# A graph network's filter layer: three comparison tables of VectorE in float32 in place of bfloat16

## The chip, the cores and the metric

One core of one Trainium2 chip runs the whole program. The metric is the device time of one execution in microseconds (us), median of several runs.

## The reference, cut to what matters

```python
def _L0_gnn_ref(x, f_ij, rcut_ij, pairlist, ...):
    h = x @ w_in + b_in                                  # 12500 x 64
    Wij = ssp(f_ij @ w_f1 + b_f1) @ w_f2 + b_f2          # 412500 edges x 64
    Wij = Wij * rcut_ij[:, None]
    idx_i, idx_j = (pairlist[0], pairlist[1])            # src, dst; dst is sorted
    x_ij = h[idx_j] * Wij
    agg = jax.ops.segment_sum(x_ij, idx_i, num_segments=n_atoms)
    return ssp(agg @ w_o1 + b_o1) @ w_o2 + b_o2

x = _layernorm(x + _L0_gnn_ref(...))
x = _layernorm(x + _L1_gnn_ref(...))                     # a graph convolution, not touched
```

## The kernel before

The filter layer goes through the 412500 edges in 403 groups of 1024 (128 partitions, 8 edges each). For each group TensorE, ScalarE and VectorE make the messages, split in three bfloat16 parts. VectorE also gives every edge a rank in the bucket of its source (98 buckets of 128 nodes): `hot` compares a table of bucket numbers (`digit`) with the edges' buckets, TensorE turns the counts into prefixes, and the products `hot` x prefix are reduced to ranks. GpSimd then writes the rows of a group to `msg_tab` with 8 indirect DMAs, at places made from the ranks. From group 201 on, bucket after bucket is read back while the groups go on (a "segment" of 13, 8 or 10 tiles beside nearly every group): `seg_low` holds the low digits of its rows, `seg_hot` compares a table of node numbers with them, and TensorE sums with `seg_hot` as weights. The buffers of rows are two, so ScalarE fills one only when the scatters of two groups before have landed; each engine takes its work in program order.

Of the kernel before, what the change touches and what calls it, by code (L numbers as in the profile page):

```python
# [27 lines left out]
BF16 = mybir.dt.bfloat16  # L28
I32 = mybir.dt.int32
U32 = mybir.dt.uint32  # L30
# [8 lines left out]
J = 8  # L39
# [39 lines left out]
NBK = HI  # L79
# [7 lines left out]
SEG = 13  # L87
# [748 lines left out]
def filter_layer(nc, m, io):  # L836

    sems = filter_stages(nc, m, io)
    nc.clear_and_free_semaphores(sems)
    nc.all_engine_barrier()  # L840


def filter_stages(nc, m, io):
# [4 lines left out]
    ps, work = m.ps, m.work  # L848

    def slots(at, width, n=2):  # L850
        return [work[:, at + width * s:at + width * s + width] for s in range(n)]
# [12 lines left out]
    far = work[:, 9728:10240].bitcast(BF16)  # L864
    tile_hot = m.spare[:, 0:NBK]
    prod = work[:, 10240:10240 + NBK * J].rearrange("p (h j) -> p h j", j=J)
    digit = work[:, 11024:11024 + NBK * J // 2].bitcast(BF16).rearrange("p (h j) -> p h j", j=J)
    lower = work[:, 11416:11544]
    sidx = [v.bitcast(U32) for v in slots(11544, J)]
    rank = slots(11560, J)  # L870
    count = slots(11576, 1)
    degrow = m.arena[0:1, :]

    seg = [m.xs_wide[:, SEG * MROW // 2 * t:SEG * MROW // 2 * (t + 1)].bitcast(BF16).rearrange("p (r c) -> p r c", c=MROW)
           for t in range(2)]
    seg_hot = m.xs_wide[:, 2522:2522 + P * SEG // 2].bitcast(BF16)
    seg_low = m.xs_wide[:, 3354:3362].bitcast(BF16)
    seg_small = m.xs_wide[:, 3362:3362 + F]
    seg_agg = [m.xs_wide[:, 3426 + F * t:3426 + F * t + F] for t in range(2)]
    node_early = m.xs_wide[:, 3554:3554 + P * BT // 2].bitcast(BF16).rearrange("p (n r) -> p n r", r=BT)  # L880
# [2144 lines left out]
```

## Time and profile before

| | before |
|---|---|
| median of 3 runs | 6959.72 us (6949.71 to 6959.81) |
| the profiled execution, its own time | 6958.35 us |
| its span in the trace | 6956.6 us |
| VectorE busy | 5305.0 us (76%) |
| GpSimd busy | 4915.4 us (71%) |
| TensorE busy, matmuls | 5689.5 us (82%) |
| ScalarE busy | 3557.0 us (51%) |

Busy shares are averages over all stages. The filter layer's groups run from about 0.2 ms to 4.4 ms of the span; the rest is the node update, the graph layer and the final norms. An instruction's duration includes the time in which the next one of its engine may already have begun, so sums of durations are a little larger than the time they fill.

### The profile page before, as it was taken

How to read it: one execution, taken by the hardware profiler on the slowest of the kernel's cores; microseconds unless marked ns; L12 is line 12 of the kernel's file. 1: busy time of each engine (PE TensorE's matmuls, PEld its weight loads, DVE VectorE, ACT ScalarE, POOL GpSimd, SP SyncE). 2: the span in 40 equal slices, each digit the busy share in tenths (PEclk: the TensorE clock that was granted, in tenths of full speed). 3: DMA queues.
4: the chain of work that ended last, by engine and by line, in shares of the span. 5: the costliest groups of instructions: out<-in, count | busy, mean ns of one | idle time of the engine just before them, and what ended most of it. 6: DMA issues, size and time to landing. Idle time of an engine off the chain costs nothing. (4 is left out here: it accounts for less than half of the span.)

```text
span 6956.6 us, 153293 instructions
## 1 busy us (share of the span) xinstructions
PE 5689.5 (82%) x42491; PEld 4106.8 (59%) x42491; DVE 5305.0 (76%) x14341; ACT 3557.0 (51%) x5610; POOL 4915.4 (71%) x5024
## 2 busy tenths in 40 slices
PE   7777778777788777777777777686999999999995
PEld 6555555555555555555555555575666666666664
DVE  7777777767777888888888888665777777777776
ACT  2555555555555555555555555343444444444444
POOL 3577777777777777777777777534777777777775
PEclk6666665666656788888777788797999999999997
DMA  4222222122121344443333343576222222222224
GB/s 132 79 86 84 86 86 83 56 57 57 56 57 57 114 122 119 121 121 114 95 98 104 108 118 114 187 261 190 77 75 75 75 74 75 76 75 75 75 75 136
DMA packets 520801, 683.26 MB, mean 98 GB/s; under 512 B 240863, under 2 KB 386319, under 8 KB 519282
## 3 DMA queue, kind: packets, MB, share of 16 engines
q1 hardware_dynamic: 307436, 347.66, 17.6%
q0 software_dynamic: 176768, 311.96, 15.1%
q10 hardware_dynamic: 36340, 21.10, 1.1%
q14 instruction: 204, 1.66, 0.1%
q8 instruction: 53, 0.87, 0.1%
HBM read 447.99 MB, written 232.24 MB: 98 GB/s over the span
## 5 line engine op out<-in xcount | busy, mean ns | idle before, releaser
L1604 POOL DMA_INDIRECT msg_tab<-big x3224 | 3175.8, 985 | 1066.3 <-issue 1047.8
L2386 POOL DMA_INDIRECT big<-y_parts,big x1520 | 1488.4, 979 | 551.8 <-issue 493.3
L2471 ACT CAST big<-ps 128x980 bf16<-128x980 f32 x852 | 830.7, 975 | 1136.2 <-PE ps L2415 1128.4
L2524 DVE TENSOR_SCALAR big<-big,dstF 128x441 bf16<-128x441 f16 (+1 forms) x3408 | 1033.2, 335 | 307.6 <-PE ps L2415 305.3
L2430 PE MATMUL ps<-big 128*128 128x384 bf16 x6958 | 1266.7, 325 | 0.0
L1324 ACT CAST big<-ps 128x512 bf16<-128x512 f32 x403 | 236.0, 586 | 1553.9 <-DMA msg_tab<-big 1548.1
L2430 PEld LDWEIGHTS ps<-big 128*128 128x128 bf16 x6958 | 620.1, 97 | 366.3
L1132 PE MATMUL ps<-big 2*128 2x512 bf16 x806 | 324.8, 493 | 581.6 <-ACT big L1308 581.5
L1140 PE MATMUL ps<-big 128*128 128x128 f32 x3224 | 693.1, 384 | 9.3 <-DVE big L1383 1.6
L1140 PEld LDWEIGHTS ps<-big 128*128 128x128 f32 x3224 | 625.4, 288 | 20.0 <-ACT big L1319 17.0
L1419 DVE TENSOR_REDUCE big<-big 128x8 f32<-128x784 f32 x403 | 628.2, 1559 | 0.0
L1159 PE MATMUL ps<-big 128*128 128x128 f32 x3224 | 591.6, 340 | 0.0
L1423 DVE TENSOR_TENSOR ps<-ps,big 128x512 f32<-128x512 f32 x403 | 281.8, 699 | 402.2 <-ACT big L1324 397.5
L1150 PEld LDWEIGHTS ps<-big 128*128 128x128 bf16 x9672 | 438.3, 117 | 249.5 <-issue 247.0
L1159 PEld LDWEIGHTS ps<-big 128*128 128x128 f32 x3224 | 500.6, 237 | 122.9 <-issue 122.9
L1404 DVE TENSOR_TENSOR ps<-ps,big 128x512 f32<-128x512 f32 x403 | 281.8, 699 | 343.8 <-PE ps L1150 339.0
L2523 DVE TENSOR_SCALAR big<-big,srcF 128x128 bf16<-128x128 f16 x1704 | 446.1, 262 | 113.9 <-PE ps L2415 108.0
L1150 PE MATMUL ps<-big 128*128 128x64 bf16 x9672 | 496.3, 223 | 0.0
L1132 PEld LDWEIGHTS ps<-big 2*128 2x128 bf16 x806 | 47.0, 98 | 703.8 <-ACT big L1308 702.5
L1174 PE MATMUL ps<-big 128*128 128x98 f32 x806 | 237.2, 386 | 269.9 <-DVE big L1415 268.1
L1312 ACT ACTIVATE big<-big 128x1024 bf16<-128x1024 bf16 x403 | 425.9, 1057 | 45.2
L1308 ACT ACTIVATE big<-ps,big 128x1024 bf16<-128x1024 f32 x403 | 441.1, 1095 | 0.0
(294 smaller groups left out, 10764.4 us busy)
## 6 DMA issues: line engine op xcount, KB each, us to landing
big<-msg_tab SPq DMA_DIRECT2D x158, 630.5 KB, 5.2
big<-in_edge_attr SPq DMA_DIRECT2D x403, 128.0 KB
msg_tab<-big POOLq DMA_INDIRECT x3224
big<-msg_tab SPq DMA_DIRECT2D x61, 485.0 KB, 4.5
msg_tab<-big SPq DMA_DIRECT2D x97, 291.0 KB
big<-msg_tab SPq DMA_DIRECT2D x36, 727.5 KB, 7.3
big<-y_parts,big POOLq DMA_INDIRECT x1520
big<-h_parts SPq DMA_DIRECT2D x403, 48.0 KB
```

The source lines that it names most:

```text
L1140: mm = pe.matmul(ps_hid[:, P * q:P * q + P], m.w1_s[:, q % 2, :], attrT[:, P * (q // 2):P * (q // 2) + P], start=True, stop=True)
L1150: mm = pe.matmul(ps_row[:, F * j:F * j + F], pick[s][:, P * j:P * j + P], hwin[s][:, F * n:F * n + F], start=(n == 0), stop=(n == 2))
L1159: mm = pe.matmul(ps_filt[:, P * q:P * q + P], hid[s][:, P * q:P * q + P], m.w2_s[:, :], start=False, stop=(q == J // 2 - 1), skip_group_ch ...
L1308: nc.scalar.activation(far, ps_dst, ACT.Abs, bias=m.negwin[:, bass.ds(g, 1)]).then_inc(far_done, 1)
L1312: nc.scalar.activation(pick[s], far, ACT.Relu, bias=1.0, scale=-1.0, accum_out=count[s]).then_inc(pick_done, 1)
L1419: nc.vector.tensor_reduce(rank[s], prod.rearrange("p h j -> p j h"), AX.X, ALU.add).then_inc(rank_done, 1)
L1604: nc.gpsimd.indirect_dma_start(out=m.msg_tab[:, :], out_offset=bass.IndirectOffsetOnAxis(ap=sidx[s][:, j:j + 1], axis=0), in_=row[s][:, j, ...
L2386: nc.gpsimd.indirect_dma_start(out=m.grow[s][:, 3 * D * j:3 * D * j + 3 * D], out_offset=None, in_=m.y_parts[:, :], in_offset=bass.Indirec ...
L2430: mm = pe.matmul(ps_rows, m.cnt[h][:, a, :], m.y_part[:, HALF * h + a, :], start=(h == 0 and a == 0), stop=(h == 1 and a == HALF - 1))
L2471: nc.scalar.copy(m.cnt[h][:, :, SLOTS * i:SLOTS * i + SLOTS].rearrange("p h (a w) -> p h a w", a=2), ps_cnt[i % 2][:, :, 0:SIDE * HALF].re ...
L2523: nc.vector.tensor_scalar(hot_lo(i, t), m.iota_half[:, 0:P], m.srcF[:, bass.ds(at, 1)], None, ALU.is_equal)
L2524: last = nc.vector.tensor_scalar(hot_cols(i, t), m.iota_half[:, 0:width_m[t]], 512.0 * h, m.dstF[:, bass.ds(at, 1)], ALU.add, ALU.is_equal)
```

## The change

`digit` and `seg_low` become float32. `hot` and `seg_hot`, which are written, and the other operand of each comparison (`m.hi16`, `node_early`) stay bfloat16. The other lines only give the buffers new places in the same memory.

```diff
@@ filter_stages
-    digit = work[:, 11024:11024 + NBK * J // 2].bitcast(BF16).rearrange("p (h j) -> p h j", j=J)
-    lower = work[:, 11416:11544]
-    sidx = [v.bitcast(U32) for v in slots(11544, J)]
-    rank = slots(11560, J)
-    count = slots(11576, 1)
+    digit = work[:, 11024:11024 + NBK * J].rearrange("p (h j) -> p h j", j=J)
+    lower = work[:, 7664:7792]
+    sidx = [v.bitcast(U32) for v in slots(7792, J)]
+    rank = slots(7808, J)
+    count = slots(7824, 1)
...
-    seg_low = m.xs_wide[:, 3354:3362].bitcast(BF16)
+    seg_low = work[:, 7840:7840 + SEG]
```

The two comparisons that read them, whose text is the same before and after:

```python
nc.vector.tensor_tensor(hot, digit, m.hi16[...].unsqueeze(1).to_broadcast([P, NBK, J]), ALU.is_equal)
nc.vector.tensor_copy(seg_low[:, 0:n], seg[s][:, 0:n, 3 * F])
nc.vector.tensor_tensor(seg_hot[...], node_early[:, :, 0:n],
                        seg_low[:, 0:n].unsqueeze(1).to_broadcast([P, P, n]), ALU.is_equal)
```

## Rows read from the trace of the kernel before

**Rows 1.** Stretches without and with segments; POOL's count is its indirect DMAs

```profile
core 0: us, PE busy (x) PEld busy (x) DVE busy (x) ACT busy (x) POOL busy (x), PEclk, DMA share, GB/s
1000.00:2000.00 1000.00, 777.53 (x4946) 543.42 (x4945) 708.67 (x1163) 580.70 (x970) 752.78 (x776) 0.65 0.22 62
...
2300.00:3000.00 700.00, 523.37 (x4277) 408.48 (x4276) 611.19 (x1131) 399.11 (x663) 530.07 (x532) 0.82 0.41 119
```

**Rows 2.** VectorE's groups by shape, 1000 to 5000 us

```profile
L1415 DVE TENSOR_TENSOR big<-big,ps 128x784 f32<-128x784 bf16 x326 | 312.7, 959 | 0.0
...
L1407 DVE TENSOR_TENSOR big<-big 128x784 bf16<-128x784 bf16 x326 | 181.4, 557 | 0.0
L1462 DVE TENSOR_TENSOR big<-big 128x1664 bf16<-128x1664 bf16 x130 | 142.3, 1095 | 4.5
```

**Rows 3.** Timeline of one group with a segment

```profile
2708.63 0.70 DVE L1423 TENSOR_TENSOR ps<-ps,big 128x512 f32<-128x512 f32 x1 [3.16 <-ACT big L1324]
...
2713.63 1.64 POOL L1604 DMA_INDIRECT msg_tab<-big  x1 [0.30 <-issue]
...
2719.30 0.70 DVE L1423 TENSOR_TENSOR ps<-ps,big 128x512 f32<-128x512 f32 x1
```

## The prediction

> In the filter layer GpSimd's scatters set the pace. Without segments 776 of them fill 1000 us, 10.31 us a group of eight, and VectorE is busy 7.3 us of that; with segments a group takes 10.53 us (532 in 700 us) and VectorE is busy 9.2 us of it [rows 1].
>
> The change takes the fast rate from the two comparisons. At 557 ns for 784 elements and 1095 ns for 1664 they run at nearly two elements a cycle; the product of the same 784 elements, which has a float32 operand, takes 959 ns [rows 2]. I expect a comparison with one float32 operand to run like that product: 0.40 us more for the rank in each of 403 groups, and, scaled by the product's time per element, about 0.8 us more for a segment of 13 tiles, 0.5 to 0.65 us for 8 or 10.
>
> The roughly 209 groups without a segment hide 0.40 us in 3 us of idle time. With a segment of 13 tiles VectorE needs between the 9.2 us that it is busy and the 10.67 us between two of its message products, the second of which waited for nothing [rows 1, 3]. With 1.2 us on top that is 10.4 to 11.9 us. I take 11.3: VectorE becomes the bound and 130 groups take 0.8 us longer, 100 us; the 64 with 8 or 10 tiles add some 15 us. The groups without a segment may give back about 5 us.
>
> The strongest way to the other side: the scatter that starts while the segment's comparison runs takes 1.64 us instead of the usual 0.97 [rows 1, 3], so the all-bfloat16 comparison seems to hold GpSimd up. If the slower form doesn't, and VectorE's idle time swallows the rest, GpSimd wins back about 0.25 us in each of 194 groups and a little elsewhere, and the kernel ends at 6905 us.
>
> I predict 7070 us, with 7010 to 7150 us as the range. The chance of faster by over 0.2% is 0.12, of within 0.2% 0.08, of slower by over 0.2% 0.80.

## The result, and the profile after

| | before | after |
|---|---|---|
| median | 6955.37 us of 4 runs (6949.71 to 6959.81) | 7101.93 us of 4 runs (7098.07 to 7102.69) |
| the profiled execution, its span | 6956.6 us | 7100.3 us |
| GpSimd's scatters, 3224 of them, mean | 985 ns | 1031 ns |

The ratio after to before is 1.0206, 95% interval 1.0194 to 1.0218: 147 us slower.

VectorE's groups after the change, by shape, between 1000 and 5000 us (busy us, mean ns of one, then the idle time before them and what ended it):

```profile
L1411 DVE TENSOR_REDUCE big<-big 128x98 f32<-128x784 bf16 x327 | 317.1, 970 | 11.2
L1407 DVE TENSOR_TENSOR big<-big 128x784 bf16<-128x784 f32 x327 | 315.4, 964 | 0.0
L1415 DVE TENSOR_TENSOR big<-big,ps 128x784 f32<-128x784 bf16 x327 | 313.8, 960 | 0.0
L1462 DVE TENSOR_TENSOR big<-big 128x1664 bf16<-128x1664 bf16 x130 | 246.0, 1892 | 4.5
...
L1462 DVE TENSOR_TENSOR big<-big 128x1024 bf16<-128x1024 bf16 x36 | 44.1, 1225 | 1.2
...
L1462 DVE TENSOR_TENSOR big<-big 128x1280 bf16<-128x1280 bf16 x28 | 41.8, 1493 | 1.0
```

The same comparison in the trace of the kernel before, with 8 and with 10 tiles:

```profile
L1462 DVE TENSOR_TENSOR big<-big 128x1024 bf16<-128x1024 bf16 x36 | 25.0, 693 | 1.2
...
L1462 DVE TENSOR_TENSOR big<-big 128x1280 bf16<-128x1280 bf16 x28 | 23.1, 826 | 1.0
```

These answer to [rows 2]. The rank's comparison (L1407) went from 557 to 964 ns and now costs as much as the product that always had a float32 operand (L1415). The segment's (L1462) went from 1095 to 1892 ns with 13 tiles, from 826 to 1493 with 10 and from 693 to 1225 with 8. The profile prints the type of the first input alone, so L1462 still reads bf16 although its second input is float32; only its time tells. The Trainium skill, "VectorE: DVE Perf Modes", section "The perf-mode tier table", puts a tensor_tensor with 16-bit operands at twice the rate of one with float32; the trace agrees, with 0.52 ns an element between the comparisons over 8 and 10 tiles before the change and 1.05 ns after it, and shows that one float32 operand of the two is enough to lose the faster rate.

The stretches of [rows 1] after the change; POOL's count is its scatters, eight a group:

```profile
1000.00:2000.00 1000.00, 784.21 (x4901) 547.92 (x4901) 744.03 (x1154) 576.18 (x960) 754.66 (x769) 0.61 0.22 62
...
2300.00:3000.00 700.00, 536.61 (x3926) 418.32 (x3925) 637.03 (x1046) 372.49 (x617) 543.26 (x494) 0.74 0.37 112
```

Without segments a group takes 10.40 us (8 x 1000 / 769), where it took 10.31; beside segments 11.34 us (8 x 700 / 494), where it took 10.53.

One group beside a segment after the change, VectorE and GpSimd from its timeline:

```profile
2701.21 0.27 DVE L1441 TENSOR_TENSOR arena<-arena,ps 1x128 f32 x1 [0.63 <-issue]
...
2701.52 0.70 DVE L1423 TENSOR_TENSOR ps<-ps,big 128x512 f32<-128x512 f32 x1
...
2704.16 0.97 POOL L1604 DMA_INDIRECT msg_tab<-big  x1 [0.30 <-DVE big L1435]
...
2705.43 0.97 POOL L1604 DMA_INDIRECT msg_tab<-big  x1 [0.30 <-issue]
...
2706.03 1.89 DVE L1462 TENSOR_TENSOR big<-big 128x1664 bf16<-128x1664 bf16 x1
...
2706.70 2.07 POOL L1604 DMA_INDIRECT msg_tab<-big  x1 [0.30 <-issue]
...
2709.07 0.97 POOL L1604 DMA_INDIRECT msg_tab<-big  x1 [0.30 <-issue]
...
2712.51 0.28 DVE L1441 TENSOR_TENSOR arena<-arena,ps 1x128 f32 x1 [0.73 <-issue]
...
2712.82 0.70 DVE L1423 TENSOR_TENSOR ps<-ps,big 128x512 f32<-128x512 f32 x1
...
2715.45 0.97 POOL L1604 DMA_INDIRECT msg_tab<-big  x1 [0.30 <-DVE big L1435]
```

Two things are to be seen, against [rows 3]. L1423 takes the high part from the message and leaves its remainder; it runs once a group, and VectorE goes from one to the next in 11.30 us and waits for no other engine. (The prediction calls L1423 the message product; that is L1404. For the length of a group it makes no difference.) VectorE's only gap is the 0.63 to 0.73 us in which the degrees' base is loaded into a register. And the scatter that starts at 2706.70, while the segment's comparison runs, takes 2.07 us, so that GpSimd's eight scatters fill the same time: 2704.16 to 2715.45 is 11.29 us. Two limits lie on top of each other, and this trace alone can't tell which of them sets the pace.

The table gives the time of a group for every kernel of this study, worked out from the timelines: the time between the remainders (L1423) over a stretch of groups, divided by their number. "Held" is what scatters took over 0.98 us, and "waits" are VectorE's waits ahead of L1423 and L1404, both for a group of the first 13-tile stretch (groups 202 to 298).

| kernel | no segment | 13 tiles, first | 8 tiles | 10 tiles | 13 tiles, late | held | waits |
|---|---|---|---|---|---|---|---|
| before | 10.32 | 10.57 | 10.48 | 10.50 | 10.65 | 0.25 | 0.51 |
| after | 10.42 | 11.34 | 10.85 | 11.01 | 11.39 | 1.02 | 0.07 |
| rank's table alone float32 | 10.40 | 10.75 | 10.68 | 10.56 | 10.81 | 0.44 | 0.28 |
| segments' table alone float32 | 10.32 | 11.04 | 10.49 | 10.66 | 11.02 | 0.73 | 0.20 |
| before, with reductions added | 10.33 | 11.09 | 10.64 | 10.77 | 11.14 | 0.39 | 0.01 |
| after, low digits in PSUM | 10.39 | 11.23 | 10.71 | 10.92 | 11.25 | 0.18 | 0.01 |
| after, VectorE relieved | 10.41 | 11.52 | 10.77 | 11.04 | 11.49 | 1.18 | 1.00 |
| after, both | 10.36 | 10.61 | 10.47 | 10.36 | 10.63 | 0.31 | 0.09 |

In the run with reductions the remainder is L1429 in place of L1423.

With 209 groups without a segment, 97 and 33 with 13 tiles, 36 with 8 and 28 with 10, the line "after" less the line "before" gives 21 + 75 + 13 + 14 + 24 = 147 us: all of the loss lies in the filter layer.

The first stretch of 13 tiles can be read as two limits. GpSimd needs about 10.30 us for eight scatters (10.32 less the 0.02 us of hold in groups without a segment) and what they are held: 10.55 us before the change, 11.32 after it. VectorE needs the group's time less its waits: 10.06 us before, 11.27 after. In six of the eight lines GpSimd's sum gives the measured time within 0.04 us; in the other two, with reductions added and with the low digits in PSUM, it gives 10.69 and 10.48 us, and VectorE, which waits 0.01 us, sets the pace.

### The profile page after: what moved, and what is told of

Same layout as the page of the kernel before. It is cut to its first block and busy times, and to the rows that moved or that the text cites. A ratio compares the mean times of both kernels' runs of the same rounds, so it can differ in the third digit from the quotient of the medians.

```text
span 7100.3 us, 153293 instructions
## 1 busy us (share of the span) xinstructions
PE 5870.0 (83%) x42491; PEld 4240.1 (60%) x42491; DVE 5612.2 (79%) x14341; ACT 3562.2 (50%) x5610; POOL 5071.9 (71%) x5024
## 5 line engine op out<-in xcount | busy, mean ns | idle before, releaser
L1604 POOL DMA_INDIRECT msg_tab<-big x3224 | 3324.9, 1031 | 1066.0 <-issue 1015.0
L1132 PE MATMUL ps<-big 2*128 2x512 bf16 x806 | 342.4, 517 | 484.4 <-ACT big L1308 482.3
L1140 PE MATMUL ps<-big 128*128 128x128 f32 x3224 | 733.1, 401 | 5.7 <-DVE big L1383 1.8
L1140 PEld LDWEIGHTS ps<-big 128*128 128x128 f32 x3224 | 664.3, 304 | 12.7 <-ACT big L1319 9.3
L1159 PE MATMUL ps<-big 128*128 128x128 f32 x3224 | 620.7, 352 | 0.0
L1159 PEld LDWEIGHTS ps<-big 128*128 128x128 f32 x3224 | 526.2, 248 | 128.1 <-issue 128.1
L1404 DVE TENSOR_TENSOR ps<-ps,big 128x512 f32<-128x512 f32 x403 | 281.8, 699 | 336.3 <-PE ps L1150 330.1
L1423 DVE TENSOR_TENSOR ps<-ps,big 128x512 f32<-128x512 f32 x403 | 281.9, 699 | 246.1 <-ACT big L1324 239.2
L1182 PE MATMUL ps<-big 128*128 128x192 bf16 x2258 | 389.6, 358 | 64.8 <-DVE big L1462 64.5
```

What stands on the lines that cost most here:

```text
L1140: mm = pe.matmul(ps_hid[:, P * q:P * q + P], m.w1_s[:, q % 2, :], attrT[:, P * (q // 2):P * (q // 2) + P], start=True, stop=True)
L1159: mm = pe.matmul(ps_filt[:, P * q:P * q + P], hid[s][:, P * q:P * q + P], m.w2_s[:, :], start=False, stop=(q == J // 2 - 1), skip_group_ch ...
L1604: nc.gpsimd.indirect_dma_start(out=m.msg_tab[:, :], out_offset=bass.IndirectOffsetOnAxis(ap=sidx[s][:, j:j + 1], axis=0), in_=row[s][:, j, ...
```

## The experiments

The first four ran on one chip beside the kernel before (6963.41 us there, median of 7), the last two on another (6958.53 us, median of 13).

### One table at a time

Of the change, only the rank's table is kept:

```diff
-    seg_low = work[:, 7840:7840 + SEG]
+    seg_low = m.xs_wide[:, 3354:3362].bitcast(BF16)
```

> Only the rank's table is float32; the segments' comparison is all bfloat16 again. Theory A (VectorE's own serial time is the bound beside segments): groups without a segment take 10.42 us as after the change; beside segments of 13 tiles the 0.41 us come on top of a serial time of about 10.1 us, so they take about 10.7 us. In all about 6955 + 20 + 30 = 7005 us. Theory B (the float32 comparison holds GpSimd's scatters up for as long as it runs, and that sets the pace): the rank's comparison holds a scatter up by about 0.1 us a group without segments, and 0.25 us by the segment's comparison stays as before: about 6990 us. Both forecast clearly less than half of the 147 us of the full change.

Measured: 7002.92 us, ratio 1.0055 (1.0038 to 1.0072), 40 us over the kernel before beside it. The interval, 26 to 50 us, holds what both theories forecast, so the time doesn't part them.

Of the change, only the segments' table is kept:

```diff
-    digit = work[:, 11024:11024 + NBK * J].rearrange("p (h j) -> p h j", j=J)
+    digit = work[:, 11024:11024 + NBK * J // 2].bitcast(BF16).rearrange("p (h j) -> p h j", j=J)
```

> Only the segments' table is float32; the rank's comparison is all bfloat16 again. Theory A (VectorE's serial time): groups without a segment go back to 10.32 us; beside 13 tiles VectorE needs 10.1 + 0.8 = 10.9 us, so those groups take about 10.95 us in place of 10.57; with 8 tiles nearly nothing, with 10 about 0.1 us. In all about 6955 + 55 = 7010 us. Theory B (GpSimd held up): a scatter is held for up to 1.1 us beside every segment of 13 tiles, as after the change, so those groups take about 11.3 us and the kernel about 7070 us.

Measured: 7025.26 us, ratio 1.0087 (1.0070 to 1.0104). The two halves alone cost 0.55% and 0.87%, together 2.06%: more than their sum, as when slack is used up once. Where only the segments' table is float32, groups without a segment are back at 10.32 us, so their loss after the change comes from the rank's comparison. The 13-tile groups took 11.04 us, between the two theories' 10.95 and 11.3, and the kernel lost 62 us, near theory A's 55 and outside the interval for theory B's 115. But VectorE waited 0.28 and 0.20 us a group in these two runs, and GpSimd's 10.30 us with the hold of 0.44 and 0.73 us gives 10.74 and 11.03 us: here held scatters set the pace, held for less time than theory B supposed.

### VectorE busy for longer, the comparisons unchanged

```diff
@@ the kernel before, in dve_windows
                 nc.vector.tensor_tensor(hot, digit, ..., ALU.is_equal).then_inc(hot_done, 1)
+                busy(7840, 328)
...
+            filler = work[:, 11024:11416].bitcast(BF16)
+
+            def busy(at, n):
+                nc.vector.tensor_reduce(work[:, at:at + 1], filler[:, 0:n], AX.X, ALU.add)
...
                 nc.vector.tensor_tensor(seg_hot[...], ..., ALU.is_equal).then_inc(seg_hots, 1)
+                busy(7841, {SEG: 700, 8: 448, 10: 572}[n])
```

> The kernel before, with both comparisons all bfloat16, and a reduction of a constant table behind each of them on VectorE, whose result nobody uses: about 0.41 us behind the rank's, and 0.8, 0.65 or 0.5 us behind the segment's with 13, 10 or 8 tiles. A reduction has one tensor operand. Theory A (VectorE's serial time): groups beside 13 tiles take 11.3 us as after the change; those without segments stay at 10.32 us, since their 10.42 us after the change come from held scatters; in all about 7080 us. Theory B (what counts is how long scatters are held up, not how long VectorE is busy): all groups stay where they were, about 6960 us.

Measured: 7039.59 us, ratio 1.0110 (1.0093 to 1.0127). VectorE and GpSimd in two groups of its timeline (L1417 is the added reduction, L1468 the segment's comparison, L1429 the message's remainder, L1441 the places; `lower`, `sidx`, `rank` and `count` lie where the change puts them):

```profile
2703.89 1.09 DVE L1468 TENSOR_TENSOR big<-big 128x1664 bf16<-128x1664 bf16 x1
2704.91 0.87 DVE L1417 TENSOR_REDUCE big<-big 128x1 f32<-128x700 bf16 x1
...
2710.42 0.70 DVE L1429 TENSOR_TENSOR ps<-ps,big 128x512 f32<-128x512 f32 x1
...
2721.58 0.70 DVE L1429 TENSOR_TENSOR ps<-ps,big 128x512 f32<-128x512 f32 x1
```

```profile
2703.86 0.97 POOL L1611 DMA_INDIRECT msg_tab<-big  x1 [0.31 <-issue]
...
2713.63 0.97 POOL L1611 DMA_INDIRECT msg_tab<-big  x1 [1.16 <-DVE big L1441]
```

Longer VectorE time alone is enough to slow the 13-tile groups to 11.09 us: GpSimd now waits for the places (1.16 us in the group shown), and scatters are held 0.39 us a group, not much more than the 0.25 us before. With that hold GpSimd alone would need 10.69 us. That refutes theory B as the only cause. The groups without a segment stayed at 10.33 us although VectorE is busy 0.3 us longer in each: there VectorE's time costs nothing. The expected 7080 us were missed because a reduction behind the rank's comparison hides the wait for that comparison's result, so the two fillers lengthened VectorE's part of a group by about 1.1 us, not 1.2, and the 13-tile groups stopped short of 11.3; those with 8 and 10 tiles lost 0.16 and 0.27 us, less than the 0.37 and 0.51 us after the change.

### The comparison as slow, but with one tensor in SBUF

```diff
@@ the changed kernel
-    seg_low = work[:, 7840:7840 + SEG]
+    seg_low = ps[:, 4, 128:128 + SEG]
...
+                dve.wait_ge(total_made, SEG_FROM[phase] + k + 2)
                 nc.vector.tensor_copy(seg_low[:, 0:n], seg[s][:, 0:n, 3 * F]).then_inc(seg_lows, 1)
```

> The changed kernel, with the segment's low digits in PSUM in place of SBUF: the comparison is as slow (I expect 1.88 us for 13 tiles), but has only one tensor operand in SBUF. Theory B (the comparison with two tensors in SBUF holds GpSimd's scatter, 2.07 us in place of 0.97, and that sets the pace): no scatter is held any more by it, groups beside segments fall from 11.34 to 10.5 us and the kernel takes about 6985 us. Theory A (VectorE's serial time is the bound there): the groups beside segments stay at 11.3 us and the kernel at about 7095 us, with the scatters back at 0.97 us and GpSimd waiting for VectorE's places in their stead.

Measured: 7076.91 us, ratio 1.0167 (1.0150 to 1.0184). From its timeline (L1463 is the segment's comparison, L1605 the scatter):

```profile
2706.00 1.89 DVE L1463 TENSOR_TENSOR big<-big,ps 128x1664 bf16<-128x1664 bf16 x1
```

```profile
2705.97 0.97 POOL L1605 DMA_INDIRECT msg_tab<-big  x1 [0.30 <-issue]
2707.24 0.97 POOL L1605 DMA_INDIRECT msg_tab<-big  x1 [0.30 <-issue]
...
2715.99 0.97 POOL L1605 DMA_INDIRECT msg_tab<-big  x1 [1.23 <-DVE big L1435]
```

The comparison takes the same 1.89 us, and the scatter that starts in the midst of it takes 0.97 us, not 2.07; of the 202 that started during a segment's comparison none took over 0.98 us. So the hold comes from the second tensor in SBUF and not from the comparison's length or type. The 0.18 us of hold that are left come from the rank's comparison. The added wait for TensorE cost nothing: VectorE waits 0.01 us a group. But the groups only fell from 11.34 to 11.23 us: GpSimd spends what it saved waiting for the places. With theory B's cause gone most of the loss stayed (114 us over the kernel before beside it); I took theory A as shown, with B adding 0.1 us.

### VectorE relieved, with and without the hold

```diff
@@ the changed kernel; and the changed kernel with the low digits in PSUM
-                base = dve.value_load(m.base_i[0:1, bass.ds(g, 1)], min_val=0, max_val=N)
                 dve.wait_ge(deg_turned, ready(g, 2))
-                here = degrow[:, bass.ds(base, P)]
+                here = degrow[:, 0:P]
```

> The changed kernel with VectorE relieved at another place: each group's degree counts are added at a fixed place of their row, so VectorE no longer loads the group's base into a register (0.63 us of idle time ahead of that addition in the timeline). It leaves out where the degrees belong, so the degrees of the second layer are wrong; both comparisons are as after the change. Theory A (VectorE's serial time): groups beside 13 tiles fall from 11.34 by up to 0.6 us, to about 10.75 us, those with 8 or 10 tiles to 10.5 to 10.6; about 7010 us in all. Theory B (GpSimd held up): a scatter is still held for up to 1.1 us beside each such group, so they stay above 11.2 us and the kernel above 7080 us.

Measured: 7118.18 us, ratio 1.0225 (1.0208 to 1.0242). That is theory B's number: theory A alone falls. From its timeline (L1461 is the segment's comparison, L1603 the scatter):

```profile
2708.19 1.89 DVE L1461 TENSOR_TENSOR big<-big 128x1664 bf16<-128x1664 bf16 x1
...
2715.68 0.70 DVE L1423 TENSOR_TENSOR ps<-ps,big 128x512 f32<-128x512 f32 x1 [1.55 <-ACT big L1324]
```

```profile
2707.04 0.97 POOL L1603 DMA_INDIRECT msg_tab<-big  x1 [0.30 <-issue]
2708.32 2.61 POOL L1603 DMA_INDIRECT msg_tab<-big  x1 [0.30 <-issue]
2711.23 0.97 POOL L1603 DMA_INDIRECT msg_tab<-big  x1 [0.30 <-issue]
```

VectorE has time again (the gap of 0.63 us is gone, and it waits 1.00 us a group for ScalarE, which waits for scatters to land), and still the 13-tile groups take 11.52 us. GpSimd waits for nothing; it is held. No longer tied to VectorE's places, a scatter can start right behind the comparison's start, and is then held the longest: 2.61 us.

> The same relief (degrees added at a fixed place, no register load on VectorE), and the segment's low digits in PSUM too, so that the segment's comparison holds no scatter. Theory A (VectorE's serial time is the bound, held scatters add only what they leave): groups beside 13 tiles take 10.65 to 10.7 us, little less than with the relief alone, and the kernel about 7000 us. Theory B: the hold was the larger part; with it gone those groups fall to about 10.4 us, at least 0.8 us below the run with the relief alone, and the kernel is about 100 us below that run.

Measured: 6974.01 us, ratio 1.0021 (1.0011 to 1.0030), 144 us below the run with the relief alone. The stretch from 2400 to 3000 us in the kernel before, in the changed kernel, with the low digits in PSUM, with VectorE relieved, and with both, in this order:

```profile
2400.00:3000.00 600.00, 446.83 (x3641) 346.58 (x3641) 521.83 (x965) 341.59 (x567) 454.74 (x456) 0.82 0.41 120
```

```profile
2400.00:3000.00 600.00, 460.58 (x3383) 360.04 (x3379) 547.19 (x899) 318.66 (x530) 465.21 (x423) 0.74 0.37 111
```

```profile
2400.00:3000.00 600.00, 461.39 (x3406) 359.52 (x3407) 553.04 (x905) 326.29 (x536) 422.96 (x427) 0.75 0.39 113
```

```profile
2400.00:3000.00 600.00, 442.96 (x3354) 343.01 (x3352) 536.41 (x886) 314.48 (x523) 466.87 (x417) 0.76 0.36 110
```

```profile
2400.00:3000.00 600.00, 462.91 (x3623) 360.56 (x3624) 581.70 (x961) 343.59 (x567) 456.80 (x453) 0.79 0.42 120
```

POOL's counts are 456, 423, 427, 417 and 453 scatters. Over the kernel before beside each, the changed kernel takes 147 us more, with the low digits in PSUM 114 us, with VectorE relieved 160 us (its interval overlaps with that of the changed kernel) and with both 15 us. Either remedy alone gives little or nothing, both together give back 131 us. That theory B's gap between the last two runs came out larger than it forecast (144 us), while the groups stopped at theory A's 10.6 us, fits neither alone: two limits of the same height, and both come from the slower comparison. The 10.61 us are GpSimd's 10.30 us and the 0.31 us for which the rank's comparison still holds its scatters; VectorE needs 10.52 us there, as with the relief alone, and waits 0.09 us.

## Why the prediction was right in its time, and where its steps were off

**The cause.** In each group of 1024 edges VectorE makes a rank's comparison (`hot`), and beside a segment, the piece of a bucket that is read back meanwhile, also a segment's comparison (`seg_hot`); GpSimd writes the group's rows with eight scatters, its indirect DMAs. With one float32 operand in place of none the comparisons take 964 ns in place of 557 (784 elements) and 1892 in place of 1095 (1664 elements, a segment of 13 tiles). Beside such a segment that raises two limits at once to about 11.3 us a group, where a group took 10.6: VectorE's own serial time, from 10.1 us, and GpSimd's eight scatters, from 10.6 us, since a scatter that starts during the comparison is held until shortly after its end. With the segment's low digits in PSUM, which takes the segment's hold away and leaves the comparison as slow, the kernel still took 7077 us; with VectorE relieved of a register load of 0.65 us a group (each group's degrees are then added at a fixed place, which leaves out where they belong) and the hold left, 7118 us; with both, 6974 us, against 7102 us after the change and 6955 to 6963 us before it.

**The slower form and its prices: right.** The prediction took the price of the comparison from a product of the same size that had a float32 operand, 959 ns: 0.40 us more for the rank and 0.8 us for 13 tiles. Measured: 0.41 and 0.80 us; for 10 and 8 tiles 0.67 and 0.53 us, where it said 0.5 to 0.65. The 0.8 us don't follow from the scaling that it names: 959 ns for 784 elements, scaled to 1664, is 2.04 us, 0.94 us over the 1095 ns. The rows show a fixed part beside 1.05 ns an element, which such a scaling counts too often. Its "nearly two elements a cycle" fits the slope, 0.52 ns an element against 1.05, but not whole instructions, which became 1.73 times as long.

**The 13-tile groups: the size was right.** It said 11.3 us in place of 10.5, 100 us in 130 groups. They take 11.34 us in the first stretch and 11.39 in the later one, in place of 10.57 and 10.65: 75 + 24 = 99 us. The 11.3 us were a pick between 10.4 and 11.9; VectorE's serial time, the group less its waits, was 10.06 us before the change and is 11.27 after it. The 10.67 us of its upper bound, which it read between two subtractions of the message's high part and took for message products, still held a wait of 0.37 us for TensorE.

**"VectorE becomes the bound": half of the truth.** VectorE's serial time does reach 11.3 us, and reductions of nearly the added length, put into the kernel before, cost 76 us while scatters were held 0.39 us a group in place of 0.25. But GpSimd reaches the same 11.3 us by itself: 10.30 us for eight scatters and 1.02 us of hold. The prediction used the 0.25 us of hold of the kernel before only as something that might be won back; it should have asked what a hold of the longer comparison would come to. Had VectorE had more slack, its sum would have been too low: with VectorE relieved the 13-tile groups took 11.52 us. That one limit gave the right time was luck in so far as the other, which it left out, stood at the same height.

**The strongest other way: its premise was wrong.** It supposed that the slower form might not hold scatters. It holds them for longer: for a group of the first 13-tile stretch 1.02 us in place of 0.25. What decides is two tensor inputs in SBUF, not their type: the same comparison with one input in PSUM left the scatter at 0.97 us.

**The groups without a segment: wrong sign.** They were to give back 5 us and cost about 21 us, 10.42 us in place of 10.32. VectorE has time there, as the prediction said: a reduction put behind the rank's comparison left them at 10.33 us. But GpSimd sets the pace there (its scatters follow each other with the usual 0.30 us between them), and the longer rank's comparison catches a scatter more often and holds it for longer (0.09 us a group in place of 0.02). With the segments' table alone in float32 they stayed at 10.32 us, with the rank's alone they took 10.40.

**The 8- and 10-tile groups: too small.** 15 us were forecast, 27 came (13 + 14), from the same two limits.

The errors of the last two terms, 26 and 12 us, less 1 us for the 13-tile groups and the 4 us by which the kernel before ran faster beside this run than the 6959.72 us that the sum started from, make 33 us; the forecast of 7070 us was 32 us short of 7102.

**TensorE's clock is not the cause.** The granted clock between 2400 and 3000 us fell from 0.82 to 0.74 of full speed after the change. With the reductions added to the kernel before it was 0.80 there and the 13-tile groups took 11.09 us all the same; with the segments' table alone in float32 it was 0.75 and they took 11.04. After the change VectorE waits for other engines only 0.07 us a group.

## What to carry to other kernels

A VectorE instruction has two prices where GpSimd issues indirect DMAs: its own time, and the time for which it holds GpSimd if both its tensor inputs are in SBUF. Work out both limits for the stage, and how each moves with the change. If an experiment removes one suspect and nothing happens, that doesn't clear the suspect: another limit may be as high, so remove both before saying which it was. Before making one operand of an elementwise comparison float32, look for an instruction of the slower form and the same size in the same trace; it gave the price of the rank's comparison within 1% (959 ns for 964). Scaled by the element to a comparison twice as large it overshoots.

## What the runs showed of the hardware

- A scatter that GpSimd starts while a segment's comparison with two tensors in SBUF runs, and that is lengthened by it, ends 0.83 to 0.86 us after the comparison, wherever in it it started (89 scatters before the change, 191 after it, 174 with VectorE relieved of its register load, by their timelines): started 0.67 us into it, it took 2.07 us (comparison's end 2707.92, scatter's end 2708.77); 0.13 us into it, 2.61 us (2710.08 and 2710.93). Before the change it was the same with bfloat16: a scatter that started at 2713.63 and took 1.64 us ended at 2715.27, 0.84 us after the comparison whose line stands below. So it is a wait for the end of the instruction and not a shared rate. A scatter begun before the comparison, in some groups by less than 0.1 us, or up to 0.04 us behind its start, took its usual 0.97 us. Where in the comparison a scatter happens to fall therefore decides whether it costs nothing or 1.6 us.

```profile
2713.34 1.09 DVE L1462 TENSOR_TENSOR big<-big 128x1664 bf16<-128x1664 bf16 x1
```

- The Trainium skill, "SBUF — State Buffer", section "Who interferes with whom", says that a VectorE instruction with two SBUF inputs contends with a GpSimd instruction that reads SBUF. The runs agree: a scatter took 2.07 us with both inputs in SBUF, 0.97 us with one of them in PSUM, and 0.96 to 0.97 us where it started during one of the added reductions. In the same section the Trainium skill says that the order of issue decides who blocks. For a scatter that comes second the runs agree; where the comparison comes second they don't: all 130 comparisons over 13 tiles after the change began while a scatter ran, and each took 1.89 us, as long as those with one input in PSUM.
- A segment's comparison over rows of 13 bfloat16 took 1095 ns, those over 8 and 10 took 693 and 826 ns; by the 0.52 ns an element between the last two, 1664 elements would take 1026 ns, and rows of 14 would take 1092. That would fit an odd row that costs as much as the next even one, but no run tries another odd row, so it isn't shown. In the slower form there is no such step: 1225, 1493 and 1892 ns lie on one line, 1.04 to 1.05 ns an element.
